# One attention and FFN kernel: the first slot rebuilt on pairs of tiles, the FFN one slot later, the last row by VectorE

### What does this kernel compute?

```python
q = (y @ Wq + bq) / 16;  k = y @ Wk + bk;  v = y @ Wv + bv      # y: 2048 x 256 per core
w = softmax(causal(q @ k.T), axis=-1)
x = layernorm(y + (w @ v) @ Wo + bo)
gate, up = fp4_linear(x, w_gate), fp4_linear(x, w_up)           # 704 columns each
out = layernorm(x + fp4_linear(silu(gate) * up, w_down))
# fp4_linear(x, w): both sides quantised in blocks of 16 along the contracted dimension
# (scale = max|.| / 6, values rounded to 0, .5, 1, 1.5, 2, 3, 4, 6), then x @ w.T
```

### What was edited?

Head: pair 1 of y is loaded behind Wv and Wo, and each of these has a semaphore of its own. wqk is made and split ahead of the turning of pair 0. Queries of chunk 0 are projected in two halves of 256 columns, one for each pair; the values and scores of tile 0 follow as soon as pair 0 has its half, and the half of pair 1 comes after them. The maxima of FIRST are taken in two parts, the first of them (the gate rows) ahead of the rests of the first half; the magic numbers of FIRST and the maxima of SECOND go to slot 1. LEAD is 7 in place of 6, which puts the whole FFN one slot later, and the parts of its weights move one to two slots. Tail: the residuals and norms of the tiles 13 and 14 come behind the rests of tile 15, in rows of their own, and the last row's second norm is a square root by ScalarE, then a reciprocal and one subtract-and-multiply by VectorE, where it was a power by GpSimd between three ScalarE operations.

```diff
-LEAD = 6
+LEAD = 7
...
-X_SLOT = (7, 8, 9, 10, 11, 11, 12, 12, 13, 13, 14, 14, 15, 15, 16, 17)
+X_SLOT = (8, 9, 10, 11, 11, 12, 12, 13, 13, 14, 14, 15, 15, 16, 16, 17)
...
+M_QK, M_QBIAS, M_COLUMNS, M_VO, M_VBIAS = 2, 3, 4, 5, 6
+
+
+
+UNITS_BESIDE = {3: (0,), 4: (1,), 6: (2,), 7: (3,), 8: (4,), 9: (5,)}
+UNITS_LAST = {9: (6,), 10: (7, 8, 9)}
...
-SECOND_INVERSE_SLOT, SECOND_DIVIDE_SLOT, SECOND_SIZE_SLOT, SECOND_ADD_SLOT, SECOND_ROUND_SLOT = 0, 1, 3, 3, 4
-DOWN_MAX_SLOT, DOWN_DIVIDE_SLOT, DOWN_SIZE_SLOT, DOWN_ADD_SLOT, DOWN_ROUND_SLOT = 1, 3, 5, 5, 6
+FIRST_SIZE_SLOT, SECOND_MAX_SLOT = 1, 1
+SECOND_INVERSE_SLOT, SECOND_SIZE_SLOT, SECOND_ADD_SLOT, SECOND_ROUND_SLOT = 2, 4, 4, 5
+DOWN_MAX_SLOT, DOWN_DIVIDE_SLOT, DOWN_SIZE_SLOT, DOWN_ADD_SLOT, DOWN_ROUND_SLOT = 3, 5, 7, 7, 8
...
             sp.dma_start(blocks(raw_k, H), Wk.rearrange("(k p) n -> p k n", p=P)).then_inc(k_loaded, 16)
             load(0)
+            sp.dma_start(blocks(raw_v, H), Wv.rearrange("(k p) n -> p k n", p=P)).then_inc(v_loaded, 16)
+            sp.dma_start(blocks(raw_o, H), Wo.rearrange("(k p) n -> p k n", p=P)).then_inc(o_loaded, 16)
             load(1)
-            sp.dma_start(blocks(raw_v, H), Wv.rearrange("(k p) n -> p k n", p=P)).then_inc(vo_loaded, 16)
-            sp.dma_start(blocks(raw_o, H), Wo.rearrange("(k p) n -> p k n", p=P)).then_inc(vo_loaded, 16)
             gu = blocks(raw_gu, H)
             full, rest = divmod(INNER, P)
-            sp.dma_start(gu[:, 0:full, :], wg[0:full * P, :].rearrange("(j p) n -> p j n", p=P)).then_inc(w_loaded[FIRST], 16)
+            sp.dma_start(gu[:, 0:full, :], wg[0:full * P, :].rearrange("(j p) n -> p j n", p=P)).then_inc(gate_loaded, 16)
...
             def store(tile):
-                wait(sp, x2_done, after(tile))
-                sp.dma_start(out_v[tile], x2[:, tile % 2, :]).then_inc(stored[tile % 2], 16)
+                if tile < LAST:
+                    wait(sp, x2_done, after(tile))
+                    sp.dma_start(out_v[tile], x2[:, tile % 2, :]).then_inc(stored[tile % 2], 16)
+                else:
+                    sp.wait_ge(last_row, 1)
+                    sp.dma_start(out_v[tile], z1[:, :]).then_inc(stored[tile % 2], 16)
...
             def weights(s):
 
-                if s == -1:
+                if s == 0:
                     w_divided(pool, FIRST)
+                    residual(0)
+                    w_added_magic(pool, FIRST)
                     w_bounds(pool, SECOND)
-                    w_added_magic(pool, FIRST)
-                    residual(0)
+                    residual(1)
                     w_rounded_magic(pool, FIRST)
                     w_scaled(pool, FIRST)
+                    w_divided(pool, SECOND)
...
+                if m3 == LAST:
+
+                    act.wait_ge(rstd_set, roots_at(LAST + 1))
+                    act.activation(minus_root[:, :], rstd1(LAST), ACT.Copy, scale=-1.0).then_inc(sign_turned, 1)
+                    act.activation(table_probe[:, :], eps[:, :], ACT.Sqrt)
...
-                if m6 is not None and m4 != LAST:
+                if m6 is not None and m4 != LAST and m6 != LAST:
                     norm2(s)
-                if m7 is not None:
+                if m6 == LAST:
+                    act.wait_ge(ln2, after(LAST, 3))
+                    act.activation(deviation_of_last[:, :], mv2(LAST)[:, 1:2], ACT.Sqrt,
+                                   bias=eps[:, :]).then_inc(last_deviation_set, 1)
+                if m7 is not None and m7 != LAST:
                     result(m7)
 
...
+            def gate_part_maxima():
+                gate_part = INNER // P * H
+                dve.wait_ge(gate_loaded, 16)
+                dve.tensor_reduce(winv[:, FIRST, 0:gate_part // BLOCK], blocks(w_raw[FIRST][:, 0:gate_part]), AX.X, ALU.max,
+                                  apply_absolute_value=True).then_inc(gate_maxima, 1)
+
+            def seam_maxima():
+                seam = INNER // P * H
+                dve.wait_ge(w_loaded[FIRST], 16 * 2)
+                dve.tensor_reduce(winv[:, FIRST, seam // BLOCK:DW // BLOCK], blocks(w_raw[FIRST][:, seam:DW]), AX.X, ALU.max,
+                                  apply_absolute_value=True).then_inc(w_quant[FIRST], 1)
...
             dve.wait_ge(turned_w, T_K)
             dve.tensor_copy(raw_kT, psS[:, ROWS:ROWS + KH * H]).then_inc(kT_set, 1)
-            rest_of_work(*first_work[0])
-            rest_of_work(*first_work[1], psA)
...
-            w_maxima(FIRST)
-            w_bounds(dve, FIRST)
-            w_inverse(FIRST)
...
-            rest_of_work(*first_work[2])
-            rest_of_work(*first_work[3], psB)
-            w_maxima(SECOND)
-            dve.wait_ge(attn_w_act, B_VO_HI)
...
-            w_magics(dve, FIRST)
-
             def weights(s):
 
+                if s == FIRST_SIZE_SLOT:
+                    w_magics(dve, FIRST)
+                if s == SECOND_MAX_SLOT:
+                    w_maxima(SECOND)
...
             def residual2(tile):
-                wait(dve, c2_set, after(tile - 1))
+                if tile < LAST - 1:
+                    wait(dve, c2_set, after(tile - 1))
                 dve.wait_ge(down_done, after(tile))
-                dve.scalar_tensor_tensor(out=nz2[:, :], in0=nx1[:, tile % N_SLOTS, :], scalar=rstd1(tile),
+                if tile == LAST:
+                    dve.wait_ge(sign_turned, 1)
+                    dve.scalar_tensor_tensor(out=nz_of(tile), in0=nx1[:, tile % N_SLOTS, :], scalar=minus_root[:, :],
+                                             in1=down_bank(tile), op0=ALU.mult, op1=ALU.subtract).then_inc(ln2, 1)
+                    return
+                dve.scalar_tensor_tensor(out=nz_of(tile), in0=nx1[:, tile % N_SLOTS, :], scalar=rstd1(tile),
                                          in1=down_bank(tile), op0=ALU.mult,
                                          op1=ALU.add if h_by_vector(tile) else ALU.subtract).then_inc(ln2, 1)
 
...
+            def last_result():
+                dve.wait_ge(last_deviation_set, 1)
+                dve.reciprocal(root_of_last[:, :], deviation_of_last[:, :]).then_inc(last_root, 1)
+                dve.wait_ge(last_root, 1)
+                dve.tensor_scalar(z1[:, :], nz_of(LAST), mv2(LAST)[:, 0:1], root_of_last[:, :],
+                                  ALU.subtract, ALU.mult).then_inc(last_row, 1)
...
-                if m6 is not None and at_end:
-                    residual2(m6)
-                    stats2(m6)
-                    moments2(m6)
+                if m5 == LAST:
+                    norm2(LAST - 2)
+                    norm2(LAST - 1)
+                if m6 == LAST:
+                    norm2(LAST)
+                    last_result()
...
+            def rest_of_half(pair, m):
+                dve.wait_ge(proj_hi_set, half_count(pair, m))
+                dve.scalar_tensor_tensor(out=half_dst(pair, m, qT_lo), in0=half_bank(pair, m),
+                                         scalar=qbias[:, m:m + 1],
...
+            for m in range(KH):
+                dve.wait_ge(attn_w_act, B_QK_HI + 1 + m)
+                dve.tensor_tensor(wqk_lo[:, m, :], score_bank(m)[:, 0:H], wqk_hi[:, m, :].bitcast(F32),
+                                  ALU.subtract).then_inc(attn_w, 1)
+            rest_of_work("pair", 0)
...
+                              ALU.subtract).then_inc(attn_w, 1)
+            gate_part_maxima()
+            rest_of_half(0, 0)
+            rest_of_half(0, 1)
+            dve.wait_ge(attn_w_act, B_VO_HI)
+            dve.tensor_tensor(wvo_lo[:, :, 0:H], blocks(psS[:, ROWS:ROWS + KH * H], H),
+                              wvo_hi[:, :, 0:H].bitcast(F32), ALU.subtract).then_inc(attn_w, 1)
+            seam_maxima()
+            dve.wait_ge(gate_maxima, 1)
+            w_bounds(dve, FIRST)
+            w_inverse(FIRST)
+            maximum(0, None, None)
+            exponent_bias(0)
+            rest_of_work("pair", 1)
+            rest_of_v(0)
+            dve.wait_ge(made, M_VBIAS)
+            dve.tensor_copy(vbias[:, :], psO[:, 0:H]).then_inc(attn_w, 1)
+            rest_of_half(1, 0)
+            rest_of_half(1, 1)
+            for item in chunk_work(0):
+                rest_of_work(*item)
...
             keep_awake(8)
-            do_work(*first_work[0])
-            keep_awake(4)
-            do_work(*first_work[1], bank=psA)
-            pe.wait_ge(attn_w_act, B_QT)
-            pe.wait_ge(kT_set, 1)
-            for m in range(KH):
...
-            pe.wait_ge(vo_loaded, 16 * 2)
-            turn_w(2, raw_v).then_inc(turned_w, 1)
...
-            pe.wait_ge(attn_w, A_QK)
-            pe.wait_ge(yT_lo_set, work_count(*first_work[1]))
-            do_work(*first_work[2])
-            do_work(*first_work[3], bank=psB)
...
-            pe.wait_ge(attn_w, A_VO)
...
-                    if m5 != LAST - 1:
-
-                        pe.wait_ge(ln2, after(m6 if m5 < LAST else m6 - 1, 3, 1))
+                    if m5 < LAST - 1:
+
```

(164 more changed lines are left out.)

87 lines of the change are left out of this document (19 added, 68 removed).

### What does the profiler show before the change?

How to read it: one execution, slowest core, us unless ns; L and a number is a source line. 1 busy time by engine, 2 the same in 40 slices (tenths; PEclk the granted TensorE clock), 3 DMA queues, 4 the chain that set the end, 5 groups by cost and what they waited for, 6 DMA issues and landing times.

```text
span 291.9 us, 5157 instructions; the slowest of 8 cores (287.9 to 291.9 us)
## 1 busy us (share of the span) xinstructions
PE 272.8 (93%) x1873; PEld 253.5 (87%) x1873; DVE 223.8 (77%) x497; ACT 161.1 (55%) x344; POOL 145.8 (50%) x154
## 2 busy tenths in 40 slices
PE   5798999999889999999999999999999999999963
PEld 3687778898878998899999989989999999999952
DVE  0268799997967867879695785875659999898893
ACT  2245464654365857394764847729354555555443
POOL 3027995236203473847469272580464744554512
PEclk9999999999999999999999999999999999999998
DMA  4790010101000000000000000000000000000001
GB/s 96 207 312 7 0 39 1 36 2 36 2 0 1 6 6 0 2 10 2 4 6 2 27 2 0 27 2 26 6 0 27 20 18 20 18 18 29 31 18 56
DMA packets 9196, 8.21 MB, mean 28 GB/s; under 512 B 1553, under 2 KB 8914, under 8 KB 9170
## 3 DMA queue, kind: packets, MB, share of 16 engines
q1 hardware_dynamic: 8352, 7.87, 8.9%
q10 hardware_dynamic: 818, 0.00, 0.2%
HBM read 5.31 MB, written 2.10 MB: 25 GB/s over the span
## 4 chain that ended last, share of the span: by engine, by line
PE 56%; DVE 27%; ACT 6%; issue 4%; DMA 3%; POOL 2%; SPq 0%; DVEq 0%; ACTq 0%; POOLq 0%
PE psS L1235 10%; PE psS L1239 9%; PE psS L1236 9%; PE psO L1235 6%; PE psO L1239 6%; PE psO L1236 6%; DMA y_in<-in_L_attn_y_all 3%; DVE chunk_max L1108 3%; DVE pT_lo L998 2%; PE psA L1379 2%; PE psA L1428 2%; ACT probs L844 2%; DVE hamax L1019 2%; DVE ffn L1063 2%; DVE z L1049 1%
## 5 line engine op out<-in xcount | busy, mean ns | idle before, releaser
L1235 PE MATMUL psO<-v_hi,pT_hi 128*128 128x256 f32 x136 | 39.6, 291 | 0.9 <-DVE pT_lo L998 0.7
L1236 PE MATMUL psO<-v_lo,pT_hi 128*128 128x256 f32 x136 | 38.5, 283 | 0.0
L1239 PE MATMUL psO<-v_hi,pT_lo 128*128 128x256 f32 x136 | 38.5, 283 | 0.0
L439 POOL TENSOR_TENSOR xq<-xq,xscale 128x256 f32<-128x256 f32 x16 | 10.2, 638 | 49.8 <-DVE xq L433 49.8
L844 ACT ACTIVATE probs<-psS,exp_bias 128x128 f32<-128x128 f32 (+15 forms) x16 | 18.7, 1168 | 27.9 <-DVE exp_bias L1120 27.9
L1235 PE MATMUL psS<-wgu_hi,xT_hi 128*128 128x352 f32 x96 | 32.1, 334 | 0.2 <-DVE xT_lo L1009 0.2
L1235 PE MATMUL psS<-yT_hi,qT_hi 128*128 128x512 f32 (+3 forms) x80 | 30.7, 383 | 1.5 <-DVE v_lo L1003 0.7
L502 POOL TENSOR_TENSOR hq<-ffn,hscale 128x704 f32<-128x704 f32 x15 | 20.9, 1390 | 21.2 <-DVE ffn L484 20.3
L1239 PE MATMUL psS<-wgu_hi,xT_lo 128*128 128x352 f32 x96 | 31.0, 323 | 0.0
L1236 PE MATMUL psS<-wgu_lo,xT_hi 128*128 128x352 f32 x96 | 31.0, 323 | 0.0
L1239 PE MATMUL psS<-yT_hi,qT_lo 128*128 128x512 f32 (+3 forms) x80 | 28.9, 361 | 0.0
(11 more groups left out here) (219 smaller groups left out, 870.2 us busy)
## 6 DMA issues: line engine op xcount, KB each, us to landing
y_in<-in_L_attn_y_all SPq DMA_DIRECT2D x8, 256.0 KB, 8.1
out<-x SPq DMA_DIRECT2D x16, 128.0 KB, 1.7
hq<-in_L_ffn_w_down SPq DMA_DIRECT2D x1, 704.0 KB, 8.9
ffn<-in_L_ffn_w_gate SPq DMA_DIRECT2D x1, 640.0 KB, 8.5
ffn<-in_L_ffn_w_up SPq DMA_DIRECT2D x1, 640.0 KB, 9.4
hT_x<-hT SPq DMA_DIRECT2D x12, 32.0 KB, 1.8
probs<-in_L_attn_Wq SPq DMA_DIRECT2D x1, 256.0 KB, 4.0
probs<-in_L_attn_Wk SPq DMA_DIRECT2D x1, 256.0 KB, 6.1
```

Source lines behind the costliest of these rows:

```text
L439: eng.tensor_tensor(blocks(xq[:, m % X_SLOTS, :]), blocks(xq[:, m % X_SLOTS, :]), spread(xscale[:, m % 2, :], H // BLOCK), ALU.mult).then_ ...
L1235: pe.matmul(dst, a_hi, b_hi, start=first, stop=False)
L1236: pe.matmul(dst, a_hi, b_lo, start=False, stop=False)
L1239: return pe.matmul(dst, a_lo, b_hi, start=False, stop=last)
```

### How fast was the old version?

| what | before |
|---|---|
| median of 3 runs | 294.08 us |
| the profiled execution's own time | 293.74 us |
| its span on the slowest core (6) | 291.9 us (cores 287.9 to 291.9) |
| busy: PE / VectorE / ScalarE / GpSimd | 272.8 / 223.8 / 161.1 / 145.8 us |
| PE busy, 0 to 25 us | 19.2 of 25 us |
| PE and VectorE busy, 55 to 70 us | 15.0 and 14.2 of 15 us |
| PE and VectorE busy, 120 to 200 us | 80.0 and 60.3 of 80 us |
| PE and VectorE busy, 240 to 275 us | 35.0 and 31.3 of 35 us |
| PE and VectorE busy, 275 to 292 us | 9.1 and 11.5 of 17 us |
| granted TensorE clock | 1.00 up to 285 us |

### What was predicted before the run?

TensorE was taken to bound about 55 to 275 us, with a waiting chain in the head and VectorE pacing some slots behind it. Savings 3 + 0.5 + 0 + 1.1 + 0.6 = 5.2 us took 294.08 to 288.9 us, range 286.0 to 293.5.

### What happened to the run time?

Slower: a run takes 3.9% more time than it did.

| | before | after |
|---|---|---|
| median of 4 runs | 293.73 us | 305.44 us (304.33 to 306.68) |
| ratio, 95% interval | | 1.039 (1.034 to 1.044) |
| the profiled execution: its time, its longest span | 293.74 us, 291.9 us | 306.68 us, 304.9 us (core 2) |
| spans of the 8 cores | 287.9 to 291.9 us | 297.6 to 304.9 us |
| mean granted TensorE clock of the cores | 0.995 to 0.999 | 0.971 to 0.994 |

The change made the kernel 11.7 us slower. The next fence has the chain of waits of the changed kernel on core 2, 0 to 50 us (start, length, what); it answers the earlier trace rows.

What follows compares the result with a forecast made beforehand.

Steps and rivals of the forecast that it cites:

- the strongest way to the other side: Tenth tile-slot without attention chains longer than TensorE's work, later FFN weights delay first users: 5 us lost; slower chance 0.09.
- The later weight parts relieve VectorE and return 0.5 us: Behind the head: weight parts one or two slots later take VectorE work out of its short stretch, returning 0.5 us.
- The later FFN moves equal work, 0 us: FFN one slot later: equal work moves from slots bound by TensorE to others bound by it, 0 us.
- The rival: Tenth tile-slot without attention: chain through VectorE, ScalarE and back exceeds TensorE's work; part of 5 us case, slower chance 0.09.
- The head: 4 us sooner, 1 us given back: Head: first value product at about 20.5 us, 4 us sooner; maxima of SECOND moved to slot 1 cost 1; 3 net.
- The tail: 1.7 us: Tail: tile 13's second norm leaves the chain, 1.1 us, and shorter operations from centring to last result save 0.6 us.
- The term of 1.1 us: Tail, 282.81 to 283.88 us: second norm of tile 13 leaves the chain ahead of the last rests, saving 1.1 us.
- The term of 0.6 us: Tail, 288.36 to 289.77 us: three short operations replace two of 0.5 us and a power, saving 0.6 us.

### Why was the prediction wrong?

The forecast was 288.9 us, 5.2 us less than before; 305.44 us were measured, 11.7 us more. The main cause is that two of the three parts of the FFN weights come late from GpSimd and TensorE stands waiting for them (2.6 and 3.7 us on the slowest core), then runs on at half its clock. Undoing just these two delays (the scaling of SECOND ahead of the division of DOWN; the magic numbers of FIRST in slot 0 again) took the kernel from 305.44 to 298.78 us, 6.7 of the 11.7 us. The second cause is the lag of one slot: put alone into the kernel before, it cost 4.1 us (293.93 to 298.04). If the two may be added they make 10.8 us. The tail brought 0.7 us, so some 1.6 us are left that no run assigns; falls of the clock in the new head, told below, are a candidate.

I had named both hold-ups in one sentence as the strongest way to the other side (a longer chain in the added slot without attention, and weights that hold up their first users), at 5 us lost, and gave slower by over 1% a chance of 0.09. Its second half is the main cause. The sum itself had the lag at nothing and the later weight parts as a gain.

Step by step:

- *The later weight parts relieve VectorE and return 0.5 us.* This is the step that failed worst, in sign and in size. I read the slots of the parts as VectorE's work only. Part of each step runs on GpSimd, whose queue goes in program order: the division of DOWN, put ahead of the scaling of SECOND in the same slot, waited for an inverse that VectorE makes at the end of that slot. GpSimd idled 11.8 us, had the scaling ready for the last 2.7 of them and still divided first, and TensorE waited 3.7 us. Changing this order alone took the kernel to 301.81 us, 3.6 us less. Both slot numbers were in the diff; each step's wait had to be followed from engine to engine. The Trainium skill ("TensorE: Matmul & The Clock Gate", Part 1, "Architectural detail: the array is 16× 32×32, not 1× 128×128", on engine queue depths) says that GpSimd's queue is strictly first in, first out; the trace agrees, as the scaling, ready at 59.7 us, ran at 65.0.
- *The magic numbers of FIRST can go to slot 1.* Not named as a step at all. Moving them back alone, on top of the first repair, took the kernel from 301.81 to 298.78 us. GpSimd then started adding them at about 28 us, not 32.6, and TensorE's wait for FIRST in slot 3 went from 2.6 to 0.9 us.
- *The granted clock stays at 1.00, as in the table.* The forecast assumed this without saying so. Of the eight cores before none fell in the profile ahead of 284 us; after, each fell to 1.2 GHz at least once, and lost 1.7 us (core 5) to 8.5 us (cores 2 and 6) of full-speed work by it. On core 2 TensorE had stood idle from 41.7 to 44.3 us and from 64.0 to 67.6 us ahead of falls at 44.7 and 68.5 us. Filling these two waits with matmuls of no use took away both falls on all cores and 2.2 to 2.6 us of the time, without making the weights any sooner. The Trainium skill ("TensorE: Matmul & The Clock Gate", Part 1, "What's actually happening") describes a gate with these two rates that goes by how busy TensorE was of late; the trace agrees: around the falls of core 2 windows of 0.2 to 2 us read 1.00 or 0.50, except those in which the clock changes. So the wait of 3.7 us cost more than itself: with it repaired the median core came 4.7 us sooner to tile 7.
- *The later FFN moves equal work, 0 us.* Wrong by 4.1 us. I took the slots without attention as bound by TensorE and the work as exchangeable. With the lag alone in the kernel before, the slot added is 6.9 us long, the slots with attention returned 3.9 us by tile 15 on the median core, and the passage from slot 15 to 16 became 1.4 us longer. TensorE's own idle time grew by 3.1 us: 1.7 us between tiles 6 and 12, and 1.4 us from tile 15 on, where it waits for GpSimd's scaling of hq, with VectorE busy 19.3 of 20 us. The table gave VectorE 31.3 of 35 us between 240 and 275 us, so there was hardly any room for a second limit. The rival had the place behind the attention right, but not its mechanism: the added slot itself is as long as its neighbours, 6.9 us, with TensorE busy throughout. Taking the lag out of the kernel with both repairs gave a similar size, 3.8 us from tile 9 to the end, though another wait hid it in the time.
- *The head: 4 us sooner, 1 us given back.* The first value product did come sooner, by 2.9 us on the median core (22.2 to 19.4), and tile 0's exponent by 3.1 (24.8 to 21.7). But the half of pair 1 was only moved behind it, and TensorE stands 1.3 us for its rests by VectorE: from tile 0 to tile 1 the median core takes 6.8 us after and 2.9 us before, which leaves tile 1 later than before by 0.9. I had counted the halved work ahead of tile 0 as saved and priced only the maxima of SECOND as moved. I also read the head from the slowest core, where pair 0 came late: its value product at 24.77 us was the latest of the eight. The new head also costs clock, which the forecast had at nothing: between 6 and 30 us it fell on five of the eight cores, and in the five profiled executions with this head on 27 of 40 cores, against 2 of 24 with the old one (other executions of the kernel before have cores at 0.990 to 0.993 too). What in the head does it was not tested; the change takes out one of its stretches of matmuls that keep TensorE awake (keep_awake(4)).
- *The tail: 1.7 us.* The sign held and the size was off: 0.7 us on every core (16.3 to 15.6 us from the last gated product to the end). The term of 1.1 us was mis-sized: the norm of tile 13 left its place ahead of the last rests but runs behind them, one after another with that of tile 14 and ahead of the last one, so up to the moments of the last row only 0.3 us were won. The term of 0.6 us came out at 0.7 us, and about 0.3 us were lost between the last result and the end. Put alone into the kernel before, the tail brought no shorter time: 294.67 against 293.93 us, with tile 0 of the slowest core 1.2 us later.

### What carries over to other kernels?

When a step moves to another slot, follow its whole chain through every in-order queue that it passes, and look at what stands ahead of it there and what that waits for: a step put in front of a ready one makes it wait for all that the first one waits for. A slot of work moved from one phase to another can't be put at nothing because TensorE is busy in both: look for room on the other engines too (here 4.1 us came of it). And a wait on TensorE had a second price here, the clock after it (waits of 2.6 and 3.7 us, then about 1.7 us of full-speed work lost behind each), so a forecast that adds waits should add it too; what counts as saved ahead of the first result has to be looked for behind it.

### What did the runs show of the hardware?

- The clock fell after rather short idleness. In the kernel with both repairs, core 6 had TensorE idle from 21.2 to 22.5 us, and had the low clock from 22.7 to 26.1 us (window: length, PE, PEld, DVE, ACT, POOL, clock, DMA share, GB/s):

```profile
19.00:22.00 3.00, 2.23 (x15) 1.76 (x15) 2.28 (x8) 0.64 (x3) 1.07 (x1) 1.00 0.71 258
22.00:25.00 3.00, 2.48 (x12) 2.48 (x13) 1.13 (x3) 1.81 (x4) 2.76 (x2) 0.62 0.04 13
```

  Core 0 of the same execution stood idle from 21.1 to 22.4 us and kept 1.00. So the same schedule falls on some cores and not on others, and as the slowest of eight sets the time, each such place costs more often than one core's trace shows.
- Cores of one execution start the attention up to 4.1 us apart in the kernel before (tile 0 at 23.2 to 27.3 us), with the same program. The slowest core was the one whose pair 0 of y landed last (11.8 us), and it kept that distance to the end (spans of 287.9 to 291.9 us).
